# Group 1's queries from high and low parts, with the own low part moved to VectorE

### What is the reference?

```python
mod = (silu(c) @ wmod).reshape(B, 6, 1, -1)          # six vectors of 512 per batch
h = layernorm(x) * (1 + ca) + sa                      # x: (2, 512, 512)
q, k, v = h @ wq, h @ wk, h @ wv                      # 32 query heads, 8 key/value heads of 128
q, k = rope(q), rope(k)                               # k, v repeated 4 times
att = softmax(mask(q @ k.T / sqrt(128)))
x = x + ga * ((att @ v) @ wo)
h = layernorm(x) * (1 + cb) + sb
x1, x2 = split(h @ w12.T + b12)
x = x + gb * ((silu(x1) * x2) @ w3.T + b3)
```

### What was edited?

`Q_SPLIT` goes to 1, so the queries of group 1 are made of parts too. Their high weights go to a new buffer that lies over the low part of the second value half, and the first write of that low part waits for group 1's queries (`q_made` 4). ScalarE rounds two more pieces of wq, and rounds the own rows right after the last chunk of h. The own low part goes from GpSimd to VectorE, ahead of the first rotation, and waits for the own high part and for group 0's queries (`q_made` 2). GpSimd subtracts two more pieces of wq. Pieces 2 and 3 of wq are loaded ahead of the second half of wv, and 4 and 5 behind it.

```diff
-Q_SPLIT = 2
+Q_SPLIT = 1
...
-        v_s.append(hi_lo("v1", [P, NT, V_HALF * HD]))
+        v1_hi = sb("v1_hi", [P, NT, V_HALF * HD], f32r)
+        wq_first_hi = over("wq_first_hi", [P, 2, KC // 2, GD], f32r)
+        v1_raw = over("v1_raw", [P, NT, V_HALF * HD])
+        v_s.append([v1_hi, sb("v1_lo", [P, NT, V_HALF * HD], f32r), v1_raw])
...
+        def wq_parts(w):
+            high = wq_first_hi if w < 2 * Q_SPLIT + 2 else wq_s[0]
+            return high[:, w % 2, :, :], wq_s[1][:, w % WQ_RING, :, :]
...
@@ loads (SyncE)
             load_wk(1)
-            load_wq(4)
+            load_wq(2)
+            load_wq(3)
             sp.dma_start(wv_next[:, :, :], wv[1]).then_inc(wv_next_in, 16)
             sp.dma_start(tables_sb[:, :], tables).then_inc(tables_in, 16)
+            load_wq(4)
             load_wq(5)
             sp.dma_start(mask_sb[:, :], mask).then_inc(mask_in, 16)
-            load_wq(2)
-            load_wq(3)
...
@@ project_q (TensorE)
-                                last = pe.matmul(q_bank[:, :], h_own[a][:, k, :], wq_s[b][:, w % (2, WQ_RING)[b], k % 2, :],
+                                last = pe.matmul(q_bank[:, :], h_own[a][:, k, :], wq_parts(w)[b][:, k % 2, :],
...
@@ VectorE
             def v_low(u):
                 dve.wait_ge(v_hi, u + 1)
+                if u == NT:
+                    dve.wait_ge(q_made, 4)
...
                 h_low(k)
+            dve.wait_ge(h_own_hi, 1)
+            dve.wait_ge(q_made, 2)
+            low(h_own[1][:, :, :], h_own[RAW][:, :, :], h_own[0][:, :, :], h_own_lo)
             rotate_k(0)
             rotate_q(0)
...
@@ ScalarE
             wv_high(3)
-            wq_high(2 * Q_SPLIT)
+            wq_high(2)
+            wq_high(3)
             modulate(3)
             wk_high(1)
+            act.wait_ge(h_own_made, KC)
+            high(h_own[0][:, :, :], h_own[RAW][:, :, :], h_own_hi)
             wv_next_high(0)
             wv_next_high(1)
             wv_next_high(2)
-            wq_high(2 * Q_SPLIT + 1)
+            wq_high(4)
...
             wv_next_high(3)
+            wq_high(5)
...
                     wk_high(2)
-                    high(h_own[0][:, :, :], h_own[RAW][:, :, :], h_own_hi)
...
@@ GpSimd
-            wq_low(2 * Q_SPLIT)
+            wq_low(2)
+            wq_low(3)
             wk_low(1)
             wv_next_low(0)
             add_k(0)
...
-            wq_low(2 * Q_SPLIT + 1)
+            wq_low(4)
             add_k(1)
             add_q(1)
             k_low(1)
-            own_low()
+            wq_low(5)
             wk_low(2)
```

More of the change, by code:

```diff
@@ L1067, in wq_high @@
                 act.wait_ge(*wq_done(w))
-                if w >= 2 * Q_SPLIT + 2:
+                if w >= 2 * Q_SPLIT + 4:
                     act.wait_ge(q_made, w - 1)
-                high(wq_s[0][:, w % 2, :, :], wq_raw[:, w % WQ_RING, :, :], wq_hi)
+                high(wq_parts(w)[0], wq_raw[:, w % WQ_RING, :, :], wq_hi)
             act.wait_ge(x_in[0], 16)
@@ L1226, in wq_low @@
                 nc.gpsimd.tensor_tensor(wq_s[1][:, w % WQ_RING, :, :], wq_raw[:, w % WQ_RING, :, :],
[L1227 to L1234, removed]
+                                        as_f32(wq_parts(w)[0]), ALU.subtract).then_inc(wq_lo, 1)
             pool.wait_ge(ones_made, 1)
```

### Where does the old version spend its time?

How to read it: one execution, slowest core, us unless ns; L and a number is a source line. 1 busy time by engine, 2 the same in 40 slices (tenths; PEclk the granted TensorE clock), 3 DMA queues, 4 the chain that set the end, 5 groups by cost and what they waited for, 6 DMA issues and landing times.

```text
span 179.1 us, 2711 instructions; the slowest of 8 cores (177.5 to 179.1 us)
## 1 busy us (share of the span) xinstructions
PE 171.4 (96%) x874; PEld 136.6 (76%) x874; DVE 123.7 (69%) x308; ACT 116.4 (65%) x238; POOL 104.2 (58%) x63
## 2 busy tenths in 40 slices
PE   6978999999999999999999999999999999899992
PEld 2457877675788988888898888779688888787671
DVE  1387742569857986798678859989878964787113
ACT  2326655857969976876968596649965889524310
POOL 1022528599997975977594878829996291500000
PEclk9999999999999999999999999999999999999999
DMA  6999999999940001991697099997355270000001
GB/s 78 263 399 251 319 345 326 340 334 344 342 156 0 0 0 60 305 343 57 199 260 309 0 266 322 307 311 323 107 164 211 63 221 1 0 4 2 0 0 59
DMA packets 8804, 33.08 MB, mean 185 GB/s; under 512 B 979, under 2 KB 1235, under 8 KB 7766
## 3 DMA queue, kind: packets, MB, share of 16 engines
q1 hardware_dynamic: 8790, 32.91, 56.3%
HBM read 32.65 MB, written 0.26 MB: 184 GB/s over the span
## 4 chain that ended last, share of the span: by engine, by line
PE 80%; DVE 9%; DMA 5%; issue 3%; ACT 2%; SPq 0%; ACTq 0%; DVEq 0%
PE kv_bank L378 11%; PE out_bank L480 9%; PE s_bank L439 8%; PE q_bank L412 8%; PE o_bank L466 6%; PE kv_bank L392 5%; DMA x_sb<-x_dram 5%; PE t_bank L452 4%; PE s_bank L361 3%; PE s_bank L629 3%; PE q_bank L420 2%; PE q_bank L408 2%; PE q_bank L345 2%; PE kv_bank L336 2%; PE o_bank L392 2%
## 5 line engine op out<-in xcount | busy, mean ns | idle before, releaser
L1220 POOL TENSOR_TENSOR wo_lo<-wo_raw,wo_hi 128x1024 fp32r<-128x1024 f32 x15 | 36.0, 2407 | 15.1 <-ACT wo_hi L987 14.9
L1226 POOL TENSOR_TENSOR wq_lo<-wq_raw,wq_hi 128x1024 fp32r<-128x1024 f32 x12 | 28.6, 2401 | 0.0
L1037 ACT ACTIVATE probs<-probs,neg_max 128x512 f32<-128x512 f32 (+3 forms) x32 | 17.7, 552 | 11.5 <-DVE neg_max L769 11.5
L656 DVE TENSOR_TENSOR pT_lo<-t_bank,pT_hi 128x512 fp32r<-128x512 f32 (+3 forms) x32 | 15.4, 484 | 3.7 <-ACT pT_hi L987 3.7
L987 ACT ACTIVATE wo_hi<-wo_raw 128x1024 fp32r<-128x1024 f32 x16 | 16.9, 1057 | 0.8 <-PE out_bank L480 0.8
L1058 ACT ACTIVATE probs<-probs,row_inv 128x512 f32<-128x512 f32 (+3 forms) x32 | 17.3, 558 | 0.1
L1191 POOL TENSOR_TENSOR wk_lo<-wk_raw,wk_hi 128x512 fp32r<-128x512 f32 x8 | 10.3, 1292 | 8.5 <-ACT wk_hi L987 8.5
L1211 POOL TENSOR_TENSOR kT_lo<-k_cos,kT_hi 128x512 fp32r<-128x512 f32 x8 | 10.3, 1290 | 8.5 <-ACT kT_hi L987 8.4
L987 ACT ACTIVATE pT_hi<-t_bank 128x512 fp32r<-128x512 f32 (+3 forms) x32 | 13.9, 437 | 1.9 <-PE t_bank L452 1.8
L769 DVE CUSTOM_DVE_ANT_0 probs<-s_bank,mask_sb 128x512 f32<-128x512 f32 (+3 forms) x30 | 13.7, 492 | 0.4 <-PE s_bank L439 0.4
L452 PE MATMUL t_bank<-ident_sb,probs 128*128 128x128 f32 x80 | 13.9, 275 | 0.0
(11 more groups left out here) (256 smaller groups left out, 488.8 us busy)
## 6 DMA issues: line engine op xcount, KB each, us to landing
wq_raw<-wq_dram SPq DMA_DIRECT2D x16, 512.0 KB, 10.5
wo_raw<-wo_dram SPq DMA_DIRECT2D x16, 512.0 KB, 8.9
wmod_sb<-wmod_late_dram SPq DMA_DIRECT2D x4, 1024.0 KB, 7.5
wmod_sc_sb<-wmod_sc_dram SPq DMA_DIRECT2D x4, 512.0 KB, 10.8
wk_raw<-wk_dram SPq DMA_DIRECT2D x8, 256.0 KB, 10.1
wv_raw<-wv_dram SPq DMA_DIRECT2D x2, 512.0 KB, 11.9
wv_next<-wv_dram SPq DMA_DIRECT2D x1, 1024.0 KB, 18.5
w_first<-w_dram SPq DMA_DIRECT2D x1, 1024.0 KB, 13.8
```

Source lines behind the costliest of these rows:

```text
L656: nc.vector.tensor_tensor(dst, src, as_f32(hi), ALU.subtract).then_inc(done, 1)
L1037: nc.scalar.activation(probs[t][:, :], probs[t][:, :], ACT.Exp, bias=neg_max[:, t:t + 1], scale=-1.0, accum_out=row_sum[:, t:t + 1]).then_ ...
L1220: nc.gpsimd.tensor_tensor(wo_s[1][:, w % WO_RING, :, :], wo_raw[:, w % WO_RING, :, :], as_f32(wo_s[0][:, w % 2, :, :]), ALU.subtract).then ...
L1226: nc.gpsimd.tensor_tensor(wq_s[1][:, w % WQ_RING, :, :], wq_raw[:, w % WQ_RING, :, :], as_f32(wq_s[0][:, w % 2, :, :]), ALU.subtract).then ...
```

### What were the times without the change?

| | before |
|---|---|
| time, median of 3 runs | 180.86 us |
| the profiled execution's own time | 181.03 us |
| its span on the slowest core (core 3) | 179.1 us |
| TensorE (PE) busy | 171.4 us, 96% |
| VectorE (DVE) busy | 123.7 us, 69% |
| ScalarE (ACT) busy | 116.4 us, 65% |
| GpSimd (POOL) busy | 104.2 us, 58% |
| TensorE busy from 20 to 30, 30 to 40, 40 to 50, 50 to 60 us | 10.00, 10.00, 9.98, 10.00 us |
| granted TensorE clock there | 1.00 (2.4 GHz) |
| GpSimd's `wq_lo` | 12 instructions, 28.6 us |
| ScalarE's `wq_hi` | 12 instructions, 12.6 us |

### What did the forecast say?

TensorE, busy all the time from 20 to 60 us, was taken as the bound. A +1.5 us delay, the 0.67 us saving lost to waiting, perhaps 0.1 us lost later, gave 180.86 + 1.45 = 182.3 us, range 181.4 to 183.2 us.

### What happened to the run time?

New time over old: 1.0183, so slower.

| | before | after |
|---|---|---|
| time, median | 180.9 us | 184.35 us |
| ratio to before, 95% interval | 1 | 1.0183 (1.0144 to 1.0221) |
| the profiled execution's own time | 181.03 us | 184.04 us |
| its span on the slowest core | 179.1 us (core 3) | 182.1 us (core 5) |
| mean span of all cores | 178.1 us (one execution) | 181.4 us (four executions) |

The kernel became slower: the medians differ by 3.45 us, and the ratio stands for 1.8%, or 3.3 us, more than twice the forecast 1.45 us; 184.35 us lies outside the forecast range.

The account below looks back on a forecast made before the run.

Parts of the forecast that it names:

- the forecast 1.45 us: Whole kernel: net loss added to 180.86 us; +1.5 us at TensorE's transposes, carried to the end, perhaps losing 0.1 us.
- the own low part delays the rotation by about 1.6 us: VectorE, first key rotation: waits for the query matmul ending at 34.83 us, then 0.69 us; start moves from 34.00 to 35.6 us.
- TensorE stands idle about 1.5 us for it: TensorE, transposes at 38.95 us: idle about 1.5 us, as rotation and GpSimd's two additions ahead have no slack.
- The forecast's sum: At group 1's transposes: +1.5 us, with the 0.67 us saving lost to waiting there.
- ScalarE's two added roundings fit: ScalarE, 20 to 60 us stretch: two extra roundings fit, since it waits 1.69 to 1.99 us ahead of most steps.
- the loads only trade places: Load queues: loads swap order within a stream that fills the queues until 50 us.
- the saved 0.67 us: TensorE, group 1's query product: 2.76 us from parts instead of 3.43 us; GpSimd's late addition makes TensorE wait for what it saved.
- nothing would be recovered later: TensorE after group 1's transposes: nearly always busy, so it carries the +1.5 us to the end, perhaps losing 0.1 us.

### Why was the prediction wrong?

**The main cause of the measured loss** is that the first rotation on VectorE, on which GpSimd and then TensorE hang without slack, starts 2.9 us later, by two delays in series. The larger, 1.7 us, is the own low part put ahead of the rotation; the other, 1.17 us, is a VectorE subtraction that the change does not touch, held because GpSimd's added subtraction now runs beside it. The own low part is the subtraction that makes the low part of a core's own rows of h; each delay is measured by the distance from the start of VectorE's last low part of h to TensorE's transposes of group 0's queries. That distance was 6.66 us before the change and 9.5 to 9.6 us after it. With the own low part left out it was 7.8 us; with the added GpSimd subtraction left out it was 8.4 to 8.6 us; with both left out it was 6.66 to 6.80 us on six of eight cores, and the time was 182.49 us beside 181.9 us for the kernel before, ratio 1.0034 (0.9997 to 1.0072).

**That the own low part delays the rotation by about 1.6 us, and TensorE stands idle about 1.5 us for it: right in kind, slightly low in size.** It waits for the last query matmul of group 0 in the opening stage and then runs; it costs 1.7 to 1.8 us on top of the other delay, by leaving it out of the kernel after, and 1.77 us as the only one (1.98 us on one core). It took 0.95 us instead of the 0.69 us of the forecast, as it too ran into a GpSimd subtraction. TensorE did stand idle for it, partly already ahead of group 1's keys (0.48 us) and partly ahead of the transposes (1.01 us).

**That nothing but the own low part delays the chain up to group 0's transposes: the step that failed.** The forecast's sum put GpSimd's added subtraction of a piece of wq at nothing, without giving a reason; it weighed idle time for ScalarE alone, and brought GpSimd in only behind the rotation. Looking at GpSimd's own queue would not have helped: even with the added work it was free for the first addition. But GpSimd's idle time around 32 us was where VectorE made its last low part of h. With a GpSimd subtraction running, that VectorE instruction took 1.78 to 1.88 us instead of 0.69 us on every core, ending about 0.55 us after GpSimd's, and TensorE waited 1.10 us for it. One more such GpSimd subtraction put into the kernel before, with nothing else changed, brought the same 1.86 us, the same wait of 1.09 us and 1.17 us on the path. The Trainium skill, page "SBUF — State Buffer", section "SBUF: two separate sides", describes this: VectorE and GpSimd share a pair of SBUF ports under an exclusive lock, the one that starts first holds it for the whole instruction, and a VectorE operation with two SBUF inputs is among those that need it, against a GpSimd operation that reads SBUF. This case's traces agree: the delay ends about 0.55 us behind the end of GpSimd's instruction, which leaves room for VectorE's own work, GpSimd's next one is held in turn (1.75 us for 1.29 us), and VectorE subtractions with one operand in PSUM keep their 0.64 us beside a busy GpSimd. The profile books the held time as busy, not as a wait.

**That ScalarE's two added roundings fit and the loads only trade places: right on most cores, but tighter than it was read.** The forecast said that ScalarE waits 1.69 to 1.99 us ahead of most of its steps. From 20 to 50 us on the core that was read, only three of its waits are that long, and just one of them, 1.95 us ahead of the last chunk of h, is where the second added rounding (1.06 us) went. That rounding also had to wait for its piece of wq, by 0.79 us on one core of the kernel after; there the last chunk of h came 0.5 us later and TensorE waited 1.49 us instead of 1.10 us. It is a third, smaller delay, seen in full on one core of eight.

**That the saved 0.67 us would be taken back by GpSimd's queue: right.** From group 0's transposes to group 1's it took 9.86 to 9.88 us after and 9.80 to 9.84 us before. With GpSimd's subtraction ahead of group 1's additions left out, it took 9.40 us: 0.47 us came back. The remaining 0.2 us waited for VectorE's rotation and the additions themselves.

**That nothing would be recovered later: right, and a little more was lost.** From group 1's transposes to TensorE's last product it took 126.3 to 126.5 us after and 126.2 us before. What holds these 0.1 to 0.3 us is open. They stay when either or both of the two delays are taken out, and the kernel before with one more GpSimd subtraction does not have them.

The sum is 1.17 + 1.7 + 0.04 + 0.2 = 3.1 us on a core. The mean spans over all cores differ by 3.3 us and the medians by 3.45 us. No run separates what is left: the time is the slowest core's, cores leave the opening stage nearly 2 us apart, and ScalarE's delay comes on top on some. The range of 181.4 to 183.2 us was built around the one delay that was priced, with no room for a second in series.

### What carries over to other kernels?

When work is moved or added on GpSimd, lay its new interval over VectorE's timeline: any VectorE instruction there that reads two SBUF operands may last until GpSimd's ends, so idle time on GpSimd is only free where VectorE has none of these on its path. And before placing an instruction ahead of a chain without slack, ask what it waits for; here a 0.69 us subtraction cost 1.7 us or more, about half of it (0.9 us) the wait for the last reader of the buffer that it overwrites.

### What did the runs show of the hardware?

A VectorE subtraction of 128x512 from SBUF took 0.69 us beside an idle GpSimd and 1.78 to 1.88 us when it began inside a GpSimd subtraction; the trace shows one long busy instruction. The hold works both ways: GpSimd's following subtraction took 1.74 to 1.75 us for 1.29 us, and one that began 0.12 us behind an earlier VectorE low part of h in the kernel after (21.60 and 21.48 us) took 1.68 us. On a core where TensorE waited 2.27 us for a load in the opening stage, its granted clock was 0.75 on average from 10 to 15 us, and the core came out of the stage 1.6 to 4 us behind the others. With the two delays gone, the later load of the rotation tables became visible on some cores, by up to 1.5 us, while it cost nothing as long as the others hid it.
